# Interleaved attention heads: both streams take the query halves in one order, and half of each closing normalisation moves into the key loop

## Chip, cores and metric

One Trainium2 chip. The program runs on all 8 cores, each on one of 8 sequences, with no exchange between them. Time is device microseconds of the slowest core. The engines are named as in the profile: PE (TensorE), DVE (VectorE), ACT (ScalarE), POOL (GpSimd, which here mostly issues DMAs), SP (SyncE).

## What is computed

One hybrid layer on x of shape (8, 2048, 1024): an attention over positions of 16 heads ("attention a"), a mixture-of-experts feed-forward, a second attention with one shared key/value head of width 64, a null key and a position bias ("attention b"), and the feed-forward again, each with layernorm and residual. The change touches attention b alone. Cut to what matters there:

```python
q = (xn @ Wq).reshape(b, n, 16, 64).transpose(0, 2, 1, 3) * scale
k, v = split(xn @ Wkv)                      # shared by all 16 heads
k, v = concat([null_k, k]), concat([null_v, v])
sim = einsum('bhid,bjd->bhij', q, k)        # n = 2048 queries, n + 1 keys
bias[h, i, j] = table[i - j + (n - 1), h]   # depends on i - j alone
sim = where(causal_mask, -max, sim + bias)
out = einsum('bhij,bjd->bhid', softmax(sim), v)
out = layernorm(out.reshape(b, n, 1024) @ Wo)
```

## The kernel before

The program writes each engine's instructions in a fixed order, with semaphore waits put in by hand (`P.do`, `P.wait`); what an engine does next is what was written next.

The heads of attention b are worked by two generators, `hstream(0)` for even heads and `hstream(1)` for odd heads, which a loop (L1380 on) advances by turns, one `yield` of each. I call one turn of both a **round**. A stream's work is a list `tasks` of (head `h`, query half `qh`). A half is 1024 queries, so `soff:soff+1024` of the PSUM tensors psA (scores) and psB (output, 64 rows, and the softmax sum in row 64) belong to the stream. Keys come in blocks of 128; causality leaves `8 * (qh + 1)` blocks: 8 for the first half and 16 for the second. A step `mt` covers one key block. In the last four steps of a task (mt from 8·qh+4) the first 512 queries are masked out, and the step works on one block of 512 columns; before, it works on two. I call them **one-block** and **two-block** steps.

One step: PE writes scores, `ksrc` times `qT`, into psA (L1273); DVE adds the constant and the bias, read with a reversed step from a buffer in arC, and writes to `biased` (arA, even mt) or `biased2v` (arD, odd mt) (L1291); ACT takes the exponential into arC (L1306); PE multiplies the exponentials of the step before with the values, into psB (L1253, `emit_av(mt - 1)`).

The bias rows come from the table `tbl` in HBM (16 rows of 4095 bf16) by a DMA that POOL issues, `sw_issue` (L1211). Its source starts at element `h*4095 + 128*m + 1024*(1-qh)`, partition p reads from p elements further, 512 or 1024 elements long: 128 KB or 256 KB out of a stretch of about 1.3 or 2.3 KB. There are two buffers per stream (m even, m odd), so the load of step m+2 is issued once the addition of step m is done.

At the end of a task (the **tail**, two yields): PE adds the null key's part to psB, twice 512 columns (L1320), and makes the null scores of the next task (L1219), ACT takes their exponential (L1228); in the next yield, for each of two 512-column blocks, ACT makes the reciprocal of the sum by Ln and Exp (L1333, L1338), PE spreads it over 64 rows (L1347), DVE copies it (L1355) and multiplies (L1364) into `optT` (a view of xnT), or into `oddsl` (arA) for odd heads, from where POOL's DMA (L1371) brings it to the other half of optT. PE's, ACT's and DVE's later work stands behind these in their queues, the other stream's too.

Stream 0 takes (h, 0), (h, 1); stream 1 takes (h, 1), (h, 0). A pair of heads takes 10 + 18 yields in stream 0 and 18 + 10 in stream 1, so 28 rounds, and there are eight pairs. I call 28 rounds a **period**. Rounds 1 to 8 hold steps 0 to 7 of stream 0's first half beside steps 0 to 7 of stream 1's second half; rounds 9 and 10 stream 0's tail; rounds 11 to 26 stream 0's second half; stream 1's first tail is in rounds 17 and 18, its first half in rounds 19 to 26; rounds 27 and 28 are the tails of both.

Of the kernel before, what the change touches and what calls it, by code (L numbers as in the profile page):

```python
# [9 lines left out]
AF = mybir.ActivationFunctionType  # L10
Alu = mybir.AluOpType
# [47 lines left out]
def build_nc():  # L59
# [69 lines left out]
    P = Prog(sems)  # L129
# [16 lines left out]
    onesT = sbuf("onesT", [128, 128], BF16)  # L146
# [29 lines left out]
    psA = psA_h.ap()  # L176
# [54 lines left out]
    optT = xnT  # L231
# [855 lines left out]
    def attn_b():  # L1087
# [91 lines left out]
        def hstream(s):  # L1179
# [3 lines left out]
            vnl = vnule[64:65, :]  # L1183
            ksrc = kvb if s == 0 else kdup
            base = s * 64
            qorder = (0, 1) if s == 0 else (1, 0)
            tasks = [(h, qh) for h in range(s, 16, 2) for qh in qorder]
            swm_p = {}
            sw_marks = {}
            rbq = {}  # L1190
# [47 lines left out]
            for ti, (h, qh) in enumerate(tasks):  # L1238
# [5 lines left out]
                def emit_av(m, ti=ti, h=h, qh=qh):  # L1244
                    qc0m = max(0, m // 4 - 2 * qh)
                    par = m % 2
                    P.wait("tensor", "S", exp_d[(ti, m)])
                    if m == 0 and ti > 0:
                        P.wait("tensor", "V", rb_done_t[ti - 1])
                    lastm = 0  # L1250
                    for l in range(qc0m, 2):
                        lastm = P.do("tensor", lambda e, m=m, l=l, par=par:
                                     e.matmul(  # L1253
                            psB[0:65, soff + l * 512:soff + l * 512 + 512],
                            vtok[:, m, :],
                            etv2(s, par, l * 512, l * 512 + 512),
                            start=(m == 0), stop=False), inc="T")
                    et_free[(ti, m)] = lastm

                for mt in range(mh):  # L1260
                    qc0l = max(0, mt // 4 - 2 * qh)
                    cntl = 2 - qc0l
                    par = mt % 2
                    swsem, swm = sw_marks[(ti, mt)]
                    if mt == 0:
                        P.wait("tensor", "S", snl)
                    else:
                        P.wait("tensor", "V", stt_prev)
                    for l in range(qc0l, 2):
                        if mt == 0 and ti > 0:  # L1270
                            P.wait("tensor", "V", rbq[(ti - 1, l)])
                        P.do("tensor", lambda e, l=l, mt=mt, h=h, qh=qh:
                             e.matmul(  # L1273
                            psA[:, soff + l * 512:soff + l * 512 + 512],
                            ksrc[base:base + 64, ts(mt)],
                            qT[base:base + 64, h // 2,
                               qh * 1024 + l * 512:qh * 1024 + l * 512 + 512],
                            start=True, stop=True), inc="T")
                    tsc = P.mark("T")
                    P.wait("vector", "T", tsc)  # L1280
                    P.wait("vector", swsem, swm)
                    bbuf = biased if par == 0 else biased2v
                    P.wait("vector", "S", exp_pp)
                    if mt <= 1 and ti > 0:
                        P.wait("vector", "V", rb_done_t[ti - 1])
                    w = 512 * cntl
                    swrev = bass.AP(arC, SWBASE + s * 2048 + par * 1024
                                    + w - 1, [[10240, 128], [-1, w]])
                    vbias = P.do("vector", lambda e, qc0l=qc0l, w=w,
                                 swrev=swrev, bbuf=bbuf:  # L1290
                                 e.scalar_tensor_tensor(  # L1291
                        bbuf[:, soff + qc0l * 512:soff + 1024],
                        psA[:, soff + qc0l * 512:soff + 1024],
                        -CSTAB, swrev, op0=Alu.add, op1=Alu.add), inc="V")
                    swm_p[(ti, mt)] = vbias
                    stt_prev = vbias
                    if mt + 2 < mh:
                        sw_issue(ti, mt + 2)
                    elif ti + 1 < len(tasks):
                        sw_issue(ti + 1, mt + 2 - mh)  # L1300
                    P.wait("scalar", "V", vbias)
                    if (ti, mt - 2) in et_free:
                        P.wait("scalar", "T", et_free[(ti, mt - 2)])
                    exp_pp = exp_prev
                    exp_prev = P.do("scalar", lambda e, qc0l=qc0l, par=par,
                                    bbuf=bbuf: e.activation(  # L1306
                        etv2(s, par, qc0l * 512, 1024),
                        bbuf[:, soff + qc0l * 512:soff + 1024], AF.Exp),
                        inc="S")
                    exp_d[(ti, mt)] = exp_prev  # L1310
                    if mt > 0:
                        emit_av(mt - 1)
                    if mt == mh - 1:
                        emit_av(mt)
                    yield
                s_lastexp = P.mark("S")
                P.wait("tensor", "V", stt_prev)
                P.wait("tensor", "S", s_lastexp)
                for l in range(2):
                    P.do("tensor", lambda e, l=l, qh=qh: e.matmul(  # L1320
                        psB[0:65, soff + l * 512:soff + l * 512 + 512],
                        vnl, enl[:, qh * 1024 + l * 512:
                                 qh * 1024 + l * 512 + 512],
                        start=False, stop=True), inc="T")
                tav = P.mark("T")
                if ti + 1 < len(tasks):
                    snl = nulls_for(ti + 1)
                yield
                exq = {}
                P.wait("scalar", "T", tav)  # L1330
                for l in range(2):
                    P.wait("scalar", "S", P.mark("S"))
                    P.do("scalar", lambda e, l=l: e.activation(  # L1333
                        invw[64:65, soff + l * 512:soff + l * 512 + 512],
                        psB[64:65, soff + l * 512:soff + l * 512 + 512],
                        AF.Ln), inc="S")
                    P.wait("scalar", "S", P.mark("S"))
                    exq[l] = P.do("scalar", lambda e, l=l: e.activation(  # L1338
                        invb[64:65, soff + l * 512:soff + l * 512 + 512],
                        invw[64:65, soff + l * 512:soff + l * 512 + 512],  # L1340
                        AF.Exp, scale=-1.0), inc="S")
                P.wait("vector", "S", s_lastexp)
                if s == 1 and odd_dma:
                    P.wait("vector", "dOD", odd_dma)
                for l in range(2):
                    P.wait("tensor", "S", exq[l])
                    P.do("tensor", lambda e, l=l: e.matmul(  # L1347
                        psA[0:64, soff + l * 512:soff + l * 512 + 512],
                        onesT[64:65, 0:64],
                        invb[64:65, soff + l * 512:soff + l * 512 + 512],  # L1350
                        start=True, stop=True), inc="T")
                    trb = P.mark("T")
                    P.wait("vector", "T", trb)
                    rbq[(ti, l)] = P.do("vector", lambda e, l=l:
                                        e.tensor_copy(  # L1355
                        biased[0:64, soff + l * 512:soff + l * 512 + 512],
                        psA[0:64, soff + l * 512:soff + l * 512 + 512]),
                        inc="V")
                    P.wait("vector", "V", rbq[(ti, l)])
                    col = qh * 1024 + l * 512  # L1360
                    dstv = (optT[0:64, h // 2, col:col + 512] if s == 0
                            else oddsl[0:64, col:col + 512])
                    rb_done_t[ti] = P.do(
                        "vector", lambda e, l=l, dstv=dstv: e.tensor_tensor(  # L1364
                            dstv,
                            psB[0:64, soff + l * 512:soff + l * 512 + 512],
                            biased[0:64, soff + l * 512:soff + l * 512 + 512],
                            Alu.mult), inc="V")
                if s == 1 and ti % 2 == 1:
                    P.wait(G, "V", rb_done_t[ti])  # L1370
                    odd_dma = P.do(G, lambda e, h=h: e.dma_start(  # L1371
                        optT[64:128, h // 2, :], oddsl[0:64, :]),
                        inc="dOD", by=16)
# [269 lines left out]
```

How the kernel before makes its waits and increments, by code:

```python
            def run(e, fn=fn, sem=sem, n=by):  # L42
                fn(e).then_inc(sem, n)
# [5 lines left out]
    def wait(self, eng, sem, val=None):  # L49
        v = self.cnt[sem] if val is None else val
        if v and v > 0:
            s = self.sems[sem]
            self.ops[eng].append(lambda e, s=s, v=v: e.wait_ge(s, v))
```

## Time and profile before

| | us |
|---|---|
| median of 2 runs | 4229.44 (4215.34 to 4243.54) |
| profiled execution | 4219.18 |
| its span on the slowest core (core 3) | 4217.6 |
| spans of the eight cores | 4193.5 to 4217.6 |

| engine | busy us | share |
|---|---|---|
| PE | 3020.2 | 72% |
| ACT | 1361.2 | 32% |
| DVE | 1342.9 | 32% |
| POOL | 379.6 | 9% |

The chain that ended last lies 52% on PE, 14% each on DVE and ACT and 9% on DMA, over the whole program. The heads of attention b run from about 2253 to 3305 us of core 3's span. The page cuts the span in 40 slices; in the ten of this stage the granted clock of PE is half of full speed. Times in the rows are us from the start of a core's own span; a wait is put down to what ended it.

### The profile page before, as it was taken

To read this page: it belongs to the slowest core of one execution; us is meant where nothing else is said; L and a number is where in the kernel's file an instruction comes from. 1 tells how busy PE (TensorE), PEld (TensorE's weight loads), DVE (VectorE), ACT (ScalarE), POOL (GpSimd) and SP (SyncE) were. 2 spreads that over 40 slices of the span, in tenths; PEclk is the share of its full clock that TensorE was granted. 3 is DMA by queue.
4 is the path that set the end of the run, shared out by engine and by line. 5 is a ranking of instruction groups with operands and counts; after the bars stand their busy time and mean duration, and the time that the engine had idled before them with its cause. 6 is when DMAs were issued, how large, how long until landed. Compare 5 with 4: busy or idle time off the path is not lost.

```text
span 4217.6 us, 33171 instructions; the slowest of 8 cores (4193.5 to 4217.6 us)
## 1 busy us (share of the span) xinstructions
PE 3020.2 (72%) x10258; PEld 999.0 (24%) x10258; DVE 1342.9 (32%) x2182; ACT 1361.2 (32%) x1738; POOL 379.6 (9%) x649
## 2 busy tenths in 40 slices
PE   4568887358874498898667667776677642889888
PEld 1223121122212143343321111111111111333333
DVE  3544002220017312112434444444444485211211
ACT  3330896006970112112003344444444220211210
POOL 0000000000000000000001112222121130000000
PEclk8568555676556698999775555555555665999999
DMA  3002003951000142332314767667675300333333
GB/s 102 0 1 46 6 0 41 110 64 25 0 10 21 40 140 90 126 141 93 95 15 73 80 68 87 86 83 84 73 84 86 42 21 1 110 140 149 111 140 130
DMA packets 64721, 296.74 MB, mean 70 GB/s; under 512 B 12706, under 2 KB 12850, under 8 KB 45352
## 3 DMA queue, kind: packets, MB, share of 16 engines
q0 software_dynamic: 57168, 275.61, 34.3%
q1 hardware_dynamic: 7384, 19.01, 1.3%
q8 instruction: 90, 1.47, 0.1%
q14 instruction: 79, 0.65, 0.1%
HBM read 313.51 MB, written 29.49 MB: 81 GB/s over the span
## 4 chain that ended last, share of the span: by engine, by line
PE 52%; DVE 14%; ACT 14%; DMA 9%; issue 7%; another core or an unknown queue 3%; DVEq 1%; ACTq 0%; POOL 0%; SPq 0%; POOLq 0%
PE psA L1010 14%; DMA arC<-tbl 7%; ACT arC L798 6%; PE psA L1055 6%; PE psB L1055 5%; PE psB L741 4%; PE psA L787 3%; PE psA L1273 3%; PE psB L1253 3%; PE psB L787 3%; ACT arC L1306 2%; PE psA L1127 2%; DVE arD L1291 2%; DVE arA L1291 1%
## 5 line engine op out<-in xcount | busy, mean ns | idle before, releaser
L1010 PE MATMUL psA<-xnT,arC 128*128 128x512 bf16 x2304 | 586.6, 420 | 0.0
L1019 ACT ACTIVATE arA<-psA,b1T_s 128x512 bf16<-128x512 f32 x256 | 175.9, 687 | 881.7 <-PE psA L1010 881.7
L1253 PE MATMUL psB<-arC,arB 128*65 128x512 bf16 x640 | 349.1, 628 | 85.7 <-ACT arC L1306 84.6
L1273 PE MATMUL psA<-arA,arB 64*128 64x512 bf16 x640 | 334.5, 610 | 82.4 <-DVE arA L1291 48.8
L798 ACT ACTIVATE arC<-psA,cm 128x2048 bf16<-128x2048 f32 x128 | 251.5, 1965 | 288.0 <-PE psB L787 278.8
L1028 DVE TENSOR_TENSOR arA<-arA,psB 128x512 bf16<-128x512 bf16 x256 | 176.0, 688 | 488.1 <-ACT arA L1019 488.1
L1010 PEld LDWEIGHTS psA<-xnT,arC 128*128 128x128 bf16 x2304 | 239.3, 106 | 333.2 <-issue 121.5
L1055 PE MATMUL psA<-arB,arA 128*128 128x512 bf16 x1152 | 295.6, 379 | 12.5 <-ACT arA L1019 8.3
L1055 PE MATMUL psB<-arB,arA 128*128 128x512 bf16 x1152 | 295.6, 379 | 0.0
L1291 DVE SCALAR_TENSOR_TENSOR arD<-psA,arC 128x1024 f32<-128x1024 f32 (+1 forms) x192 | 200.5, 1045 | 224.9 <-PE psA L1273 118.4
L1211 POOL DMA_DIRECT2D arC<-tbl x384 | 206.2, 537 | 729.5 <-DVE arD L1291 360.3
L787 PE MATMUL psA<-arB,arA 64*128 64x512 bf16 x512 | 238.2, 617 | 45.7 <-ACT arC L798 28.7
L1291 DVE SCALAR_TENSOR_TENSOR arA<-psA,arC 128x1024 f32<-128x1024 f32 (+1 forms) x192 | 198.7, 1044 | 218.1 <-DMA arC<-tbl 96.4
L1306 ACT ACTIVATE arC<-arA 128x1024 bf16<-128x1024 f32 (+1 forms) x192 | 174.4, 914 | 263.9 <-DVE arA L1291 216.9
L787 PE MATMUL psB<-arB,arA 64*128 64x512 bf16 x512 | 238.4, 617 | 27.6 <-ACT arC L798 19.9
L1306 ACT ACTIVATE arC<-arD 128x1024 bf16<-128x1024 f32 (+1 forms) x192 | 175.2, 914 | 248.8 <-DVE arD L1291 216.0
L798 ACT ACTIVATE arC<-psB,cm 128x2048 bf16<-128x2048 f32 x128 | 251.8, 1967 | 9.1 <-PE psB L787 8.5
L741 PE MATMUL psB<-xnT,arC 128*128 128x512 bf16 x768 | 170.4, 386 | 116.9 <-DMA arC<-w_inT_t 116.9
L1074 DVE SCALAR_TENSOR_TENSOR stream<-psA,stream 128x512 f32<-128x512 f32 x32 | 19.9, 683 | 558.3 <-PE psA L1065 558.3
L387 PE MATMUL psB<-identb,xn_tok 128*128 128x128 bf16 x512 | 64.3, 304 | 172.7 <-DVE xn_tok L377 172.7
L808 DVE RECIPROCAL Ra<-Sa 128x128 f32<-128x128 f32 x2 | 1.9, 954 | 549.1 <-ACT arC L798 549.1
L1253 PEld LDWEIGHTS psB<-arC,arB 128*65 128x65 bf16 x640 | 64.9, 142 | 349.2 <-issue 349.2
(235 smaller groups left out, 2648.1 us busy)
## 6 DMA issues: line engine op xcount, KB each, us to landing
arC<-w_b POOLq DMA_DIRECT2D x64, 1024.0 KB, 5.2
arB<-w_b POOLq DMA_DIRECT2D x64, 1024.0 KB, 5.1
arC<-tbl POOLq DMA_DIRECT2D x256, 256.0 KB, 4.8
w_b<-W_t POOLq DMA_DIRECT2D x2, 8192.0 KB, 127.9
arC<-tbl POOLq DMA_DIRECT2D x128, 128.0 KB, 5.7
stream<-x SPq DMA_DIRECT2D x16, 512.0 KB, 22.6
arC<-ws_b POOLq DMA_DIRECT2D x8, 1024.0 KB, 5.2
arB<-ws_b POOLq DMA_DIRECT2D x8, 1024.0 KB, 5.6
```

The lines of the kernel that those rows point to most:

```text
L741: pb=pb: e.matmul(psB[:, pb * 512:pb * 512 + 512], wjbuf[:, buf, k, :], xnT[:, k, ts(lsub, 512)], start=(k == 0), stop=(k == 7)), inc="T")
L787: qt=qt, pp=pp, mc=mc, ps=ps: e.matmul(ps[:, ts(mc, 512)], xproj[base:base + 64, qsl, ts(qt)], kpack[base:base + 64, pp, ts(mc, 512)], sta ...
L798: e.activation(edst, ps[:, :], AF.Exp, bias=cm8[:], scale=0.125, accum_out=Sa[:, hh * 16 + qt: hh * 16 + qt + 1]),
L1010: e.matmul(psA[:, ts(m, 512)], w1sl(buf, m, k), xnT[:, k, ts(lc, 512)], start=(k == 0), stop=(k == 7)), inc="T")
L1019: e.activation(hid[:, e_i, m, :], psA[:, ts(m, 512)], AF.Gelu, bias=bias[0][:, bias[1]: bias[1] + 1], scale=1.0), inc="S")
L1028: "vector", lambda e, m=m, e_i=e_i: e.tensor_tensor(hid[:, e_i, m, :], hid[:, e_i, m, :], psB[:, 0:512], Alu.mult), inc="V")
L1055: dc=dc, ps=ps, pof=pof, buf=buf: e.matmul(ps[:, pof * 512:pof * 512 + 512], hid[:, e_i, hc, ts(lt4)], w2sl(buf, hc, dc), start=(e_i == 0 ...
L1211: e.dma_start(swv2(s, par, n), bass.AP(TBLh, off, [[1, 128], [1, n]])),
L1253: e.matmul(psB[0:65, soff + l * 512:soff + l * 512 + 512], vtok[:, m, :], etv2(s, par, l * 512, l * 512 + 512), start=(m == 0), stop=False ...
L1273: e.matmul(psA[:, soff + l * 512:soff + l * 512 + 512], ksrc[base:base + 64, ts(mt)], qT[base:base + 64, h // 2, qh * 1024 + l * 512:qh * ...
L1291: e.scalar_tensor_tensor(bbuf[:, soff + qc0l * 512:soff + 1024], psA[:, soff + qc0l * 512:soff + 1024], -CSTAB, swrev, op0=Alu.add, op1=Al ...
L1306: bbuf=bbuf: e.activation(etv2(s, par, qc0l * 512, 1024), bbuf[:, soff + qc0l * 512:soff + 1024], AF.Exp),
```

## The change

1. Both streams take `qh` in the order (0, 1). A period is again 28 rounds, now 10 and 18 for both streams at once.
2. At step 8·qh+4, whose first 512 queries are complete, the null part of psB's first 512 columns, and the Ln and Exp of their sum, are issued right after that step's other work; at step 8·qh+5 PE's spread, DVE's copy and DVE's multiplication of these columns.
3. The tail keeps the second 512 columns alone. The null scores of the next task stay in it, for all 1024 columns.
4. POOL's DMA of an odd head is issued after its `qh == 1` task (it was its second task, `qh == 0`); that is the last task of the head in both.

No instruction is added or removed.

```diff
-            qorder = (0, 1) if s == 0 else (1, 0)
-            tasks = [(h, qh) for h in range(s, 16, 2) for qh in qorder]
+            tasks = [(h, qh) for h in range(s, 16, 2) for qh in (0, 1)]
...
+                    if mt == 8 * qh + 4:
+                        P.do("tensor", lambda e, qh=qh: e.matmul(
+                            psB[0:65, soff:soff + 512], vnl,
+                            enl[:, qh * 1024:qh * 1024 + 512],
+                            start=False, stop=True), inc="T")
+                        tq0 = P.mark("T")
+                        P.wait("scalar", "T", tq0)
+                        P.wait("scalar", "S", P.mark("S"))
+                        P.do("scalar", lambda e: e.activation(
+                            invw[64:65, soff:soff + 512],
+                            psB[64:65, soff:soff + 512], AF.Ln), inc="S")
+                        P.wait("scalar", "S", P.mark("S"))
+                        exq0 = P.do("scalar", lambda e: e.activation(
+                            invb[64:65, soff:soff + 512],
+                            invw[64:65, soff:soff + 512], AF.Exp,
+                            scale=-1.0), inc="S")
+                    if mt == 8 * qh + 5:
+                        P.wait("tensor", "S", exq0)
+                        P.do("tensor", lambda e: e.matmul(
+                            psA[0:64, soff:soff + 512], onesT[64:65, 0:64],
+                            invb[64:65, soff:soff + 512],
+                            start=True, stop=True), inc="T")
+                        trb0 = P.mark("T")
+                        P.wait("vector", "T", trb0)
+                        P.wait("vector", "S", exp_d[(ti, mt - 2)])
+                        if s == 1 and odd_dma:
+                            P.wait("vector", "dOD", odd_dma)
+                        rbq[(ti, 0)] = P.do("vector", lambda e: e.tensor_copy(
+                            biased[0:64, soff:soff + 512],
+                            psA[0:64, soff:soff + 512]), inc="V")
+                        P.wait("vector", "V", rbq[(ti, 0)])
...
+                        ml0 = P.do("vector", lambda e, dst0=dst0:
+                                   e.tensor_tensor(
+                            dst0, psB[0:64, soff:soff + 512],
+                            biased[0:64, soff:soff + 512], Alu.mult),
+                            inc="V")
                     yield
...
-                for l in range(2):
-                    P.do("tensor", lambda e, l=l, qh=qh: e.matmul(
-                        psB[0:65, soff + l * 512:soff + l * 512 + 512],
+                P.do("tensor", lambda e, qh=qh: e.matmul(
+                    psB[0:65, soff + 512:soff + 1024],
...
-                for l in range(2):
-                    P.wait("scalar", "S", P.mark("S"))
...
+                P.wait("scalar", "S", P.mark("S"))
...
-                if s == 1 and ti % 2 == 1:
+                if s == 1 and qh == 1:
```

## Rows read from the trace of the kernel before

**Rows 1.** Chain of waits, core 3, 2253 to 3305 us: share of the stretch by line

```profile
by line: DMA arC<-tbl 28.8%; PE psA L1273 12.5%; PE psB L1253 11.5%; ACT arC L1306 8.5%; issue 8.0%; DVE arD L1291 7.4%; DVE arA L1291 5.7%; ACT arA L1338 3.1%; PE psB L1320 3.0%; ACT arD L1333 2.9%; PE psA L1219 2.7%; DVE arA L1355 1.6%; P
```

**Rows 2.** Windows, core 3: length, busy us of five engines, granted clock, DMA share, GB/s

```profile
2384.00:2515.00 131.00, 91.84 (x180) 15.59 (x180) 60.17 (x64) 55.40 (x67) 26.29 (x49) 0.50 0.70 83
...
3039.00:3170.00 131.00, 92.39 (x182) 15.55 (x181) 60.03 (x64) 57.04 (x68) 25.78 (x48) 0.50 0.70 81
```

**Rows 3.** Timeline of DVE, core 3, one period: start, us, what, idle before

```profile
2527.06 2.34 DVE L1291 SCALAR_TENSOR_TENSOR arA<-psA,arC 128x1024 f32<-128x1024 f32 x2
...
2535.82 1.22 DVE L1291 SCALAR_TENSOR_TENSOR arA<-psA,arC 128x1024 f32<-128x1024 f32 x1 [0.38 <-PE psA L1273]
...
2539.73 1.22 DVE L1291 SCALAR_TENSOR_TENSOR arD<-psA,arC 128x1024 f32<-128x1024 f32 x1 [0.73 <-PE psA L1273]
2541.27 0.69 DVE L1291 SCALAR_TENSOR_TENSOR arA<-psA,arC 128x512 f32<-128x512 f32 x1 [0.31 <-PE psA L1273]
...
2569.25 2.35 DVE L1291 SCALAR_TENSOR_TENSOR arA<-psA,arC 128x1024 f32<-128x1024 f32 x2 [0.53 <-PE psA L1273]
...
2607.64 1.22 DVE L1291 SCALAR_TENSOR_TENSOR arA<-psA,arC 128x1024 f32<-128x1024 f32 x1 [0.52 <-PE psA L1273]
...
2641.41 0.69 DVE L1291 SCALAR_TENSOR_TENSOR arD<-psA,arC 128x512 f32<-128x512 f32 x1 [2.31 <-PE psA L1273]
...
2658.03 2.34 DVE L1291 SCALAR_TENSOR_TENSOR arA<-psA,arC 128x1024 f32<-128x1024 f32 x2
```

**Rows 4.** Timelines of PE, ACT and DVE, core 3, in a tail

```profile
2516.00 1.03 PE L1320 MATMUL psB<-arA,vnule_s 1*65 1x512 bf16 x2 [1.40 <-ACT arB L1228]
...
2519.32 0.59 ACT L1333 ACTIVATE arD<-psB 1x512 f32<-1x512 f32 x1
...
2520.72 0.59 ACT L1333 ACTIVATE arD<-psB 1x512 f32<-1x512 f32 x1
...
2521.47 0.68 DVE L1355 COPY arA<-psA 64x512 f32<-64x512 f32 x1 [10.34 <-PE psA L1347]
```

**Rows 5.** Windows, core 3, rounds 2 to 6 of a period: first and last of seven

```profile
2400.00:2412.00 12.00, 12.00 (x26) 2.07 (x25) 6.49 (x7) 6.17 (x7) 3.75 (x7) 0.50 0.92 107
...
3188.00:3200.00 12.00, 11.75 (x25) 2.02 (x25) 7.49 (x7) 6.66 (x7) 3.50 (x7) 0.50 0.96 126
```

**Rows 6.** Windows, core 3, rounds 20 to 22 of a period: first and last of six

```profile
2611.00:2623.00 12.00, 8.95 (x19) 1.37 (x17) 4.68 (x4) 4.03 (x5) 1.94 (x5) 0.50 1.07 84
...
3269.00:3281.00 12.00, 10.03 (x21) 1.56 (x19) 5.13 (x5) 4.81 (x6) 2.32 (x5) 0.50 0.96 77
```

**Rows 7.** Windows, core 3, rounds 17 to 25: four of one period, one of a later

```profile
2594.00:2606.00 12.00, 6.71 (x14) 1.14 (x14) 3.89 (x6) 5.65 (x7) 1.07 (x2) 0.50 0.82 54
2608.00:2620.00 12.00, 10.14 (x21) 1.58 (x20) 5.67 (x5) 5.29 (x6) 2.87 (x6) 0.50 0.96 70
2620.00:2632.00 12.00, 6.59 (x12) 1.22 (x12) 3.87 (x5) 3.69 (x5) 2.14 (x4) 0.50 0.97 59
2632.00:2637.00 5.00, 2.99 (x6) 0.63 (x6) 2.21 (x4) 1.89 (x3) 1.49 (x3) 0.50 0.93 79
...
3025.00:3030.00 5.00, 2.27 (x4) 0.46 (x4) 1.49 (x3) 1.26 (x2) 1.07 (x2) 0.50 0.84 67
```

**Rows 8.** Windows, core 2, columns as in rows 2

```profile
2515.00:2527.00 12.00, 12.00 (x26) 1.98 (x25) 7.43 (x7) 6.73 (x8) 3.47 (x7) 0.50 0.52 131
2594.00:2606.00 12.00, 10.67 (x22) 1.75 (x22) 6.12 (x5) 5.19 (x6) 2.68 (x5) 0.50 0.91 92
2608.00:2620.00 12.00, 5.83 (x10) 1.10 (x10) 3.45 (x5) 3.13 (x5) 2.68 (x5) 0.50 0.87 49
```

**Rows 9.** L1211, core 3: landing times of loads issued 2528 to 2556, 2608 to 2627

```profile
DMA to landing us min/median/max: 3.2/4.4/6.0
...
DMA to landing us min/median/max: 5.9/9.6/11.5
```

**Rows 10.** Chain of waits in order of time, core 3, 2608 to 2643 us

```profile
2610.53 10.28 DMA arC<-tbl
```

More of the change, by code:

```diff
@@ L1314, in hstream @@
                         emit_av(mt)
+                    if mt == 8 * qh + 4:
[29 more added lines that the diff above has]
+                        P.wait("vector", "V", rbq[(ti, 0)])
+                        col0 = qh * 1024
+                        dst0 = (optT[0:64, h // 2, col0:col0 + 512] if s == 0
+                                else oddsl[0:64, col0:col0 + 512])
+                        ml0 = P.do("vector", lambda e, dst0=dst0:
[3 more added lines that the diff above has]
+                            inc="V")
                     yield
@@ L1318, in hstream @@
                 P.wait("tensor", "S", s_lastexp)
-                for l in range(2):
-                    P.do("tensor", lambda e, l=l, qh=qh: e.matmul(
-                        psB[0:65, soff + l * 512:soff + l * 512 + 512],
-                        vnl, enl[:, qh * 1024 + l * 512:
-                                 qh * 1024 + l * 512 + 512],
-                        start=False, stop=True), inc="T")
+                P.do("tensor", lambda e, qh=qh: e.matmul(
+                    psB[0:65, soff + 512:soff + 1024],
+                    vnl, enl[:, qh * 1024 + 512:qh * 1024 + 1024],
+                    start=False, stop=True), inc="T")
                 tav = P.mark("T")
@@ L1328, in hstream @@
                 yield
-                exq = {}
                 P.wait("scalar", "T", tav)
-                for l in range(2):
-                    P.wait("scalar", "S", P.mark("S"))
[L1333 to L1341, printed above, removed]
@@ L1342, in hstream @@
-                P.wait("vector", "S", s_lastexp)
[L1343 to L1368, printed above, removed]
@@ L1369, in hstream @@
-                if s == 1 and ti % 2 == 1:
+                P.wait("scalar", "S", P.mark("S"))
+                P.do("scalar", lambda e: e.activation(
+                    invw[64:65, soff + 512:soff + 1024],
+                    psB[64:65, soff + 512:soff + 1024], AF.Ln), inc="S")
+                P.wait("scalar", "S", P.mark("S"))
+                exq1 = P.do("scalar", lambda e: e.activation(
+                    invb[64:65, soff + 512:soff + 1024],
+                    invw[64:65, soff + 512:soff + 1024],
+                    AF.Exp, scale=-1.0), inc="S")
@@ new lines, in hstream @@
+                P.wait("vector", "S", s_lastexp)
+                P.wait("tensor", "S", exq1)
+                P.do("tensor", lambda e: e.matmul(
+                    psA[0:64, soff + 512:soff + 1024],
+                    onesT[64:65, 0:64],
+                    invb[64:65, soff + 512:soff + 1024],
+                    start=True, stop=True), inc="T")
+                trb = P.mark("T")
+                P.wait("vector", "T", trb)
+                rbq[(ti, 1)] = P.do("vector", lambda e: e.tensor_copy(
+                    biased[0:64, soff + 512:soff + 1024],
+                    psA[0:64, soff + 512:soff + 1024]), inc="V")
@@ new lines, in hstream @@
+                P.wait("vector", "V", rbq[(ti, 1)])
+                col = qh * 1024 + 512
+                dstv = (optT[0:64, h // 2, col:col + 512] if s == 0
+                        else oddsl[0:64, col:col + 512])
+                rb_done_t[ti] = P.do(
+                    "vector", lambda e, dstv=dstv: e.tensor_tensor(
+                        dstv,
+                        psB[0:64, soff + 512:soff + 1024],
+                        biased[0:64, soff + 512:soff + 1024],
+                        Alu.mult), inc="V")
```

## The prediction

> **What bounds the kernel now.** The chain of waits of the stage comes first [rows 1]: 28.8% of these 1052 us lie on the transfers of the bias table, PE's two lines of steps hold 24.0%, DVE's additions 13.1%, the exponentials 8.5%. The windows by period come second [rows 2]: a period takes 131.0 us, and in it PE is busy 92, DVE 60, ACT 55 us and the DMA engines 70% of the time, so no engine is full over a whole period. The clock is granted at 0.50, the level of 1.2 GHz, in all of the stage, and I leave it there.
>
> DVE's timeline then divides the period [rows 3]. Rounds 1 to 4 take 2541.27 - 2527.06 = 14.2 us; rounds 5 to 10, with stream 0's tail, 28.0; rounds 11 to 18, with stream 1's tail, 38.4; from stream 1's step 0 of round 19 to its last addition 33.8; the tail of both 2658.03 - 2641.41 = 16.6. Sum 131.0. Where nothing else binds, a round of two two-block steps is PE's: 2539.73 - 2535.82 = 3.91 us, and PE is busy 12.00 of 12 us in the windows of rounds 2 to 6 [rows 3, 5].
>
> The windows of one sort of round are what the argument rests on. In rounds 2 to 6 core 3 moves 107 to 134 GB/s, mean 121 over seven periods, with PE full [rows 5]. In rounds 20 to 22 it moves 74 to 84, mean 79 over six periods, with the DMA engines at 96% or more and PE at 74 to 84% [rows 6]. Landing goes with it: median 4.4 us there, 9.6 here, and the chain waits 10.28 us for one load [rows 9, 10]. The demand is the larger in rounds 2 to 6. What differs is where in the table the two streams read. By `off`, in rounds 1 to 8 stream 1's source lies 4095 - 1024 = 3071 elements, 6142 bytes, behind stream 0's. In rounds 19 to 26 it is 4095 elements, 8190 bytes, two short of 8 KiB, for every pair of loads. A load reads 128 overlapping rows out of 1.3 or 2.3 KB, so it falls on few places of the memory, and I read the slow rounds as both streams falling on the same ones.
>
> **The change part by part.** *Order of halves.* Both streams now issue loads of the same (qh, m), one head apart: 4095 elements apart in all 48 loads of a period, against some 16 before. This is the term that decides. A period has 32 loads of 256 KB and 16 of 128 KB, as before. At 79 GB/s a large one takes 262 KB / 79 = 3.3 us [rows 6]. Small ones move at 79 and 67 GB/s near the end of such a stretch (four periods, mean 77), 1.7 us each, and at 59 earlier, 2.2 us [rows 7]; I take 2.0. Sum of one period: 32 x 3.3 + 16 x 2.0 = 138 us. To this comes the time in which the queue runs dry. In a tail the streams have two loads each under way and issue none. Between the last issue and the next lie the 12.9 us worked out below; four loads under way cover some 6 of them, so 7 us twice, 14 us. Period 152 us, 21 more than now.
>
> Bounds of this term. Below: core 2 alone in such rounds, its partner asking little, moves 92 GB/s [rows 8], 2.85 us a large load; with 1.7 for small ones the period is 91 + 27 + 14 = 132, as now. Above: cores 2 and 3 together move 49 + 70 = 119 GB/s when both are in such rounds, while core 2 had 131 for itself in rounds 2 to 6 with core 3 in its tail [rows 4, 7, 8]. Core 3's single loads in rounds 17 to 19 also get only 54 GB/s while core 2 has 92 [rows 7, 8]. So the two share something. If 119 is all they ever have, a core has 60: 4.4 and 2.2 us a load, 140 + 35 + 14 = 189 us. I take 79, measured on the slowest core with its partner partly in the same state.
>
> From the Trainium skill, "HBM Reference", first sections: the two cores of a pair share one HBM domain of about 716 GB/s. The trace agrees that pairs share, but 119 GB/s is far below that figure, so bandwidth as such would leave the change free of cost. "DMA: Bandwidth & Descriptors", section "Latency and other measured facts", tells of row pitches at large powers of two that halve a copy's rate, and of a few KiB of padding that restore it, the cause being inferred there. Taken over to 8190 bytes, which no figure there covers, half of 131 would be an estimate of 66 GB/s, 4.0 us a large load and about 175 us a period; the trace's 79 decides.
>
> *Tails.* A period had one tail of stream 0, one of stream 1, one of both; now it has two of both, each shorter. ACT's Ln and Exp of one block take 2520.72 - 2519.32 = 1.40 us and stand four in a row; two leave, 2.8 us. Of two null products, 1.03 us, one leaves in each stream, together about 0.9 [rows 4]. 16.6 - 3.7 = 12.9 us. DVE's copy and product of the first block (0.68 each [rows 4]) leave too, but ran beside ACT.
>
> *What moves into the loop.* Four times a period, ACT gets 1.40 us more at step 8qh+4, PE 0.5 us at each of two steps, DVE two operations of 0.68 us. Nothing is added in sum. ACT's Ln waits for PE's null product; the other stream's exponential stands behind it. DVE's copy waits for PE's spread; the other stream's addition stands behind it, and behind that its next scores and, on POOL's queue, its next load. With no cover I put at most 1.5 us on each, 6 us a period. In the forecast case it is covered by the wait for loads, since these are one-block rounds and the buffers are late anyway: 0. POOL's own order and the odd heads' DMA stay where they were in a period; its landing is now asked for five rounds later instead of a tail.
>
> *Sum.* 8 x (152 - 131) = +168 us. The profiled execution took 4219.18, so 4387 us. The median of the runs shown, 4229.44, is 0.2% above that execution.
>
> **Rivals.** *No conflict: faster.* If the slow rounds come from something other than the 8190 bytes (the partner core, or the odd heads' first halves), both streams now have it no worse than rounds 2 to 6. Then: rounds 1 to 4 14.2; twelve more two-block rounds at 3.91, 46.9; eight rounds of two one-block steps at about 2.6 (four products of 0.54 us on PE, a landing of 3.2 us at best over two rounds [rows 9]), 20.8; inserts 6; tails 2 x 12.9 = 25.8. Sum 113.7, 8 x 17.3 = 138 less: 4081 us. For it: the single loads of rounds 17 to 19 are slow with no second load of their own core beside them. Against: those of rounds 2 to 6 are fast while the partner is active in part, and small loads alone get only 79 [rows 7].
>
> *Partial: within 2%.* Loads land in 5 to 6 us throughout, neither state. Two-block rounds then take 4.2 us, one-block rounds 3.3: 67 + 26 + 6 + 26 = 125 us, 4171 us. The same outcome follows from 92 GB/s: 132 us, 4227 us. The sign turns where a large load takes about 2.8 us, that is 94 GB/s.
>
> *The pair is the bound: much slower.* Both cores of a pair read 8190 bytes apart all the time; at 119 GB/s for both the period is 189 us, 4683 us, and with 140 for both (3.75 and 1.87 us a load) 164 us, 4483 us. For it: the rows of both cores at 2608 us. Against: while one is in its tails the other has more.
>
> **How the numbers follow.** About 2% is what a measurement can tell from no change, here 84 us. Chances: loads at about the 79 GB/s measured, 0.42; pair-bound, from about 4480 on, 0.16; partial or 92 GB/s, 0.22; no conflict, 0.20. The likeliest gives 4387 us, its own range 4310 to 4480. The range reaches into the others, from 4100, which leaves out about half of the fast case, to 4520, which leaves out half of the pair-bound one: 0.18 outside. Faster by over 2%: 0.20; within: 0.22; slower: 0.58.
>
> **What would show it.** Right: GB/s of the stage near 70 in every window, DMA share over 0.9, landing median 8 us or more, the chain with over 45% on the table's transfers, PE busy about 60% of a period; ACT's four Ln and Exp of a tail become two; both streams' tails side by side twice a period; a period of about 152 us. Wrong: landing stays at 4 to 5 us, PE is full in rounds 11 to 22; then the period falls to 114 and the tails' gain is seen. If DVE's waits for PE's spread in the loop exceed 1.5 us each, the inserts were priced too low.

## The result, and the profile after

| | before | changed |
|---|---|---|
| median | 4250.37 us (10 runs) | 4383.03 us (11 runs) |
| profiled execution | 4219.18 us | 4367.12 us |
| its span on the slowest core | 4217.6 us | 4365.6 us (core 2) |

The ratio is 1.0328, 95% interval 1.0272 to 1.0385: slower. The forecast was 4387 us, 20 above the profiled execution. The ratios leave out executions in which one die ran at a lower clock; the medians hold them, and where a profiled execution below was such a one, the span given is that of the other die.

The first view is again the chain of waits of the stage, which now runs from about 2253 to 3440 us, core 2.

```profile
by line: DMA arC<-tbl 61.0%; issue 7.9%; DVE arD L1290 7.4%; DVE arA L1290 3.8%; ACT arC L1305 3.1%; PE psB L1252 2.7%; PE psA L1218 2.4%; PE psA L1272 2.0%; ACT arA L1371 1.6%; ACT arD L1367 1.5%; PE psB L1357 1.5%; ACT arB L1227 1.4%; ACT
```

Where the table's loads held 28.8% of the chain [rows 1] they hold 61.0%, and PE's two lines of steps (L1272 and L1252 now) fell from 24.0% to 4.7%. Everything else of the kernel is as it was: PE is busy 3018.4 us in the whole span, before 3020.2.

The windows say the same by period. The columns are those of [rows 2]; first core 2, then both cores of a pair over the same 400 us.

```profile
2700.00:2850.00 150.00, 95.28 (x185) 16.38 (x185) 60.32 (x65) 58.09 (x69) 26.32 (x49) 0.50 0.86 73
...
3000.00:3150.00 150.00, 95.29 (x185) 16.25 (x184) 60.33 (x65) 57.89 (x68) 26.34 (x49) 0.50 0.91 72
```

```profile
core 3: us, PE busy (x) PEld busy (x) DVE busy (x) ACT busy (x) POOL busy (x), PEclk, DMA share, GB/s
2600.00:3000.00 400.00, 257.68 (x503) 43.99 (x503) 164.85 (x174) 157.78 (x185) 70.49 (x132) 0.50 0.75 73
```

```profile
core 2: us, PE busy (x) PEld busy (x) DVE busy (x) ACT busy (x) POOL busy (x), PEclk, DMA share, GB/s
2600.00:3000.00 400.00, 256.98 (x497) 43.69 (x496) 161.36 (x171) 154.76 (x181) 70.36 (x131) 0.50 0.87 73
```

PE does the same 92 to 96 us of work a period, but in some 149 us instead of 131; the loads bring 73 GB/s where they brought 81 to 83. The clock stays at 0.50. The landing of a load, for core 2 between 2600 and 3000 us, has a median of 9.8 us, that of the slow rounds before (9.6) and over twice that of the fast ones (4.4) [rows 9]:

```profile
DMA to landing us min/median/max: 3.5/9.8/13.6
```

DVE's timeline gives the period in parts, answering [rows 3]. The rows are the first addition of round 1, of round 5, the last one ahead of the first tail, the first of round 11, of round 23, the last ahead of the second tail, and round 1 of the next period.

```profile
2724.16 2.34 DVE L1290 SCALAR_TENSOR_TENSOR arA<-psA,arC 128x1024 f32<-128x1024 f32 x2
...
2744.29 0.69 DVE L1290 SCALAR_TENSOR_TENSOR arA<-psA,arC 128x512 f32<-128x512 f32 x1 [0.54 <-DMA arC<-tbl]
...
2758.17 0.69 DVE L1290 SCALAR_TENSOR_TENSOR arD<-psA,arC 128x512 f32<-128x512 f32 x1 [2.31 <-PE psA L1272]
...
2771.14 2.34 DVE L1290 SCALAR_TENSOR_TENSOR arA<-psA,arC 128x1024 f32<-128x1024 f32 x2
...
2792.82 1.23 DVE L1290 SCALAR_TENSOR_TENSOR arA<-psA,arC 128x1024 f32<-128x1024 f32 x1 [2.15 <-DMA arC<-tbl]
2795.82 1.22 DVE L1290 SCALAR_TENSOR_TENSOR arA<-psA,arC 128x1024 f32<-128x1024 f32 x1 [1.78 <-DMA arC<-tbl]
2798.96 1.22 DVE L1290 SCALAR_TENSOR_TENSOR arD<-psA,arC 128x1024 f32<-128x1024 f32 x1 [1.92 <-DMA arC<-tbl]
...
2841.95 0.69 DVE L1290 SCALAR_TENSOR_TENSOR arA<-psA,arC 128x512 f32<-128x512 f32 x1 [2.05 <-PE psB L1252]
...
2860.09 0.69 DVE L1290 SCALAR_TENSOR_TENSOR arD<-psA,arC 128x512 f32<-128x512 f32 x1 [2.41 <-DMA arC<-tbl]
...
2873.06 2.34 DVE L1290 SCALAR_TENSOR_TENSOR arA<-psA,arC 128x1024 f32<-128x1024 f32 x2
```

| part of a period | us |
|---|---|
| four two-block rounds | 20.1 |
| four one-block rounds | 13.9 |
| tail | 13.0 |
| twelve two-block rounds | 70.8 |
| four one-block rounds | 18.1 |
| tail | 13.0 |
| sum | 148.9 |

A round of two two-block steps takes 70.8 / 12 = 5.9 us, against PE's 3.91 [rows 3], and the bracket in the middle rows names why: each addition waits 1.8 to 2.2 us for its load. This is a period from the middle of the stage. The first two took longer in both kernels, by DVE's timeline 171.1 and 156.6 us here and 139.9 and 135.5 before, and the five behind them 148 to 151 here and 131 to 133 before. Together with a shorter last period this makes the 148 us by which the spans differ.

In a tail of both streams, ACT's pair of Ln and Exp stands twice in a row instead of four times, as the timeline of ACT shows, and the whole tail is 16.6 - 13.0 = 3.6 us shorter [rows 3, 4]. That gain is real and is not seen in the total.

```profile
2719.21 0.59 ACT L1367 ACTIVATE arD<-psB 1x512 f32<-1x512 f32 x1
2719.89 0.62 ACT L1371 ACTIVATE arA<-arD 1x512 bf16<-1x512 f32 x1
2720.60 0.59 ACT L1367 ACTIVATE arD<-psB 1x512 f32<-1x512 f32 x1
2721.28 0.62 ACT L1371 ACTIVATE arA<-arD 1x512 bf16<-1x512 f32 x1
```

### The profile page after: what moved, and what is told of

Same layout as the page of the kernel before. It is cut to its first block, busy times and chain, and to the rows that moved or that the text cites. A ratio compares the mean times of both kernels' runs of the same rounds, so it can differ in the third digit from the quotient of the medians.

```text
span 4365.6 us, 33096 instructions; the slowest of 8 cores (4342.7 to 4365.6 us)
## 1 busy us (share of the span) xinstructions
PE 3018.4 (69%) x10119; PEld 1000.7 (23%) x10258; DVE 1343.2 (31%) x2182; ACT 1363.2 (31%) x1738; POOL 379.9 (9%) x649
## 4 chain that ended last, share of the span: by engine, by line
PE 45%; DMA 18%; DVE 14%; ACT 12%; issue 8%; another core or an unknown queue 2%; DVEq 1%; ACTq 0%; POOL 0%; SPq 0%; POOLq 0%
DMA arC<-tbl 17%; PE psA L1010 13%; ACT arC L798 6%; PE psA L1055 5%; PE psB L1055 5%; PE psB L741 4%; PE psA L787 3%; PE psB L787 2%; DVE arD L1290 2%; PE psA L1127 2%; DVE arA L1290 1%; ACT arA L1019 1%; DVE bnst L349 1%; DVE arA L1028 1%
## 5 line engine op out<-in xcount | busy, mean ns | idle before, releaser
L1272 PE MATMUL psA<-arA,arB 64*128 64x512 bf16 x640 | 328.4, 603 | 235.3 <-DVE arA L1290 132.9
L1252 PE MATMUL psB<-arC,arB 128*65 128x512 bf16 x640 | 345.1, 621 | 126.7 <-ACT arC L1305 126.2
L1272 PEld LDWEIGHTS psA<-arA,arB 64*128 64x128 bf16 x640 | 46.5, 102 | 502.1 <-issue 502.1
```

What stands on the lines that cost most here:

```text
L1252: e.matmul(psB[0:65, soff + l * 512:soff + l * 512 + 512], vtok[:, m, :], etv2(s, par, l * 512, l * 512 + 512), start=(m == 0), stop=False ...
L1272: e.matmul(psA[:, soff + l * 512:soff + l * 512 + 512], ksrc[base:base + 64, ts(mt)], qT[base:base + 64, h // 2, qh * 1024 + l * 512:qh * ...
```

## Experiments

Three theories had to be told apart. A: two streams whose sources lie 8190 bytes apart disturb each other's loads. B: the simultaneous order of halves makes the queue late wherever the sources lie. C: the two cores of a pair together are the bound, by bytes. "Profiled span" below is that of the slowest core of the profiled execution.

### The distance alone: rows of the table 5119 elements apart

```diff
-    TBLh = dscr("tbl", [NHEAD, 4095])
+    TBLh = dscr("tbl", [NHEAD, 5119])
...
-        P.do(G, lambda e: e.dma_start(TBL, tblsb), inc="dT", by=16)
+        P.do(G, lambda e: e.dma_start(TBL[:, 0:4095], tblsb), inc="dT", by=16)
...
-                off = h * 4095 + 128 * m + 1024 * (1 - qh)
+                off = h * 5119 + 128 * m + 1024 * (1 - qh)
```

> The changed kernel, with the bias table's rows 5119 elements apart instead of 4095 (the same 4095 are written and read). Both streams' loads then lie 10238 bytes apart instead of 8190; all instructions stay. Theory A (the distance of 8190 bytes between the two streams' sources makes the loads slow): loads land in 4 to 5 us, the period falls from about 149 us to 114 to 125 us, the time to 4080 to 4170 us. Theory B (the simultaneous order of halves and its evenly placed demand make the queue late, wherever the sources lie): no change, 4360 us within 1%. Theory C (the two cores of a pair together are the bound, by bytes): no change either.

Measured: median 4069.47 us, ratio to the kernel before 0.9636 (0.9551 to 0.9720), profiled span 4052.5. Against the changed kernel's span that is 313 us less, with nothing altered but addresses in HBM, and somewhat less than the 4080 to 4170 us that theory A gave. The chain of the stage, the windows over 114 us, and the landing of all loads, on its slowest core:

```profile
by line: PE psB L1252 32.6%; PE psA L1272 29.0%; issue 5.4%; ACT arC L1305 4.4%; DVE arA L1290 3.5%; PE psA L1218 3.4%; DVE arD L1290 2.7%; ACT arA L1371 2.2%; ACT arD L1367 2.1%; PE psB L1357 2.1%; PE psB L1315 2.0%; ACT arA L1227 2.0%; AC
```

```profile
2595.00:2709.00 114.00, 94.66 (x189) 16.43 (x188) 61.05 (x66) 58.82 (x69) 26.85 (x50) 0.50 0.55 96
```

```profile
DMA to landing us min/median/max: 3.1/3.8/8.1
```

The work of one period, which now takes 112 us by DVE's timeline, fits in one window of 114 us, the loads move 96 GB/s at a DMA share of 0.55, and they are gone from the first places of the chain. B and C both said that nothing would change; both fall as the cause of the loss. That pairs share something (below) is another matter.

### The same in the kernel before: the slow rounds move

The same three lines in the kernel before.

> The kernel before, with the table's rows 5119 elements apart. In rounds 19 to 26 the streams are then 5119 elements apart, in rounds 1 to 8 5119 - 1024 = 4095 elements, the distance that rounds 19 to 26 had. Theory A: the slow rounds move from 19 to 26 (33.8 us before, about 28 now) to rounds 1 to 8 (28 with the tail of 9 and 10, about 38 now); total within 2% of the kernel before. Theory B or C: rounds 1 to 8 stay fast and 19 to 26 slow, and nothing changes.

Measured: median 4199.24 us, ratio 0.9925 (0.9868 to 0.9981). The total hardly moves, the place does. The rows are DVE's timeline of one period: round 1, round 5, round 11, round 19 of stream 1, and the last addition of round 26.

```profile
2530.07 2.34 DVE L1291 SCALAR_TENSOR_TENSOR arA<-psA,arC 128x1024 f32<-128x1024 f32 x2
...
2549.71 0.69 DVE L1291 SCALAR_TENSOR_TENSOR arA<-psA,arC 128x512 f32<-128x512 f32 x1 [1.62 <-DMA arC<-tbl]
...
2586.27 2.36 DVE L1291 SCALAR_TENSOR_TENSOR arA<-psA,arC 128x1024 f32<-128x1024 f32 x2 [0.53 <-PE psA L1273]
...
2622.94 1.23 DVE L1291 SCALAR_TENSOR_TENSOR arA<-psA,arC 128x1024 f32<-128x1024 f32 x1 [0.52 <-PE psA L1273]
...
2646.13 0.69 DVE L1291 SCALAR_TENSOR_TENSOR arD<-psA,arC 128x512 f32<-128x512 f32 x1 [2.31 <-PE psA L1273]
```

| rounds | rows at 4095 [rows 3] | rows at 5119 |
|---|---|---|
| 1 to 10 | 42.2 us | 56.2 us |
| 11 to 18 | 38.4 us | 36.7 us |
| 19 to 26 | 33.8 us | 23.2 us |

The shift is larger than was expected for rounds 19 to 26 (about 28 us). In rounds 1 to 8 the streams are now 4095 elements apart, and it is they that are slow: windows and landing below are first of these rounds, then of rounds 19 to 26.

```profile
2538.00:2550.00 12.00, 8.81 (x19) 1.43 (x17) 5.17 (x5) 4.23 (x4) 2.14 (x4) 0.50 1.01 73
2550.00:2562.00 12.00, 4.89 (x10) 0.78 (x8) 2.46 (x4) 2.31 (x3) 1.61 (x3) 0.50 1.02 56
2625.00:2637.00 12.00, 12.00 (x25) 2.02 (x24) 7.22 (x8) 7.22 (x8) 3.85 (x8) 0.50 0.84 119
```

```profile
DMA to landing us min/median/max: 9.1/10.7/13.1
DMA to landing us min/median/max: 3.1/3.9/5.3
```

Rounds 20 to 22 had 79 GB/s [rows 6] and have 119, with PE full. Other periods show the same: in every period but the first, a window of 12 us in rounds 3 to 6 has 67 to 74 GB/s, and in six periods one in rounds 20 to 22 has 101 to 119.

### Order alone, tails alone

The order alone is the kernel before with `for qh in (0, 1)`.

> The kernel before with the order of halves alone changed: both streams take (h, 0), (h, 1); the tails stay whole. Theory A: the loads bind as in the changed kernel, and the longer tails (3.7 us each, two a period) are partly covered by loads under way: 4365 to 4430 us. A rival in which the order costs nothing and the inserts in the loop cost the time: 4160 to 4230 us.

Measured: median 4375.43 us, ratio 1.0358 (1.0281 to 1.0434), profiled span 4362.9, against 4365.6 of the whole change. Its chain:

```profile
by line: DMA arC<-tbl 56.8%; issue 8.2%; DVE arD L1290 7.1%; DVE arA L1290 3.5%; PE psB L1252 3.3%; ACT arC L1305 3.0%; PE psB L1319 2.6%; PE psA L1218 2.5%; ACT arA L1337 2.5%; ACT arD L1332 2.3%; PE psA L1272 2.1%; DVE arA L1354 1.8%; ACT
```

The order makes the whole loss. The tails that the change shortens by 3.6 us each bring nothing beside it: a period from 2728 us takes 148.6 us with whole tails, against 148.9 with the halved ones. The loads for the next task are under way during a tail, and what the tail gives up is waited for in the rounds.

The tails alone are the changed kernel with the old `qorder` (and the odd heads' DMA after every second task).

> The changed kernel with the old order of halves: only half of each tail moves into the loop. Theory: of a period the double tail loses 3.7 us and two single ones 1.9 us each, 7.4 us; the four inserts give back 0 to 6 us. 8 x (1.4 to 7.4) = 11 to 59 us less than before, 4160 to 4208 us beside a kernel before of 4219. A rival in which the inserts delay the other stream by more than 1.5 us each: slower than before, over 4230 us.

Measured: median 4192.10 us, ratio 0.9947 (0.9904 to 0.9989), profiled span 4189.4, 28 us less than before: 3.5 us a period. With the old order, moving half the tails into the loop is a small gain of about half a per cent, inside the range that was expected.

### How far apart is far enough

The changed kernel with other row distances, and with the transfers nearly taken out.

```diff
-    TBLh = dscr("tbl", [NHEAD, 4095])
+    TBLh = dscr("tbl", [NHEAD, 8191])      # 4223 and 4607 in the next two
```

> The changed kernel with the table's rows 8191 elements apart: the streams' sources are 16382 bytes apart, two bytes short of twice 8 KiB. If the place inside a stretch of 8 KiB decides, the loads are slow again: about 4360 us, landing about 10 us. If only nearness decides (the further apart, the better), it is as fast as with 5119: 4050 to 4090 us.

> The changed kernel with rows 4223 elements apart: 8446 bytes, 254 more than 8 KiB. A large load covers about 2.3 KB, so the two streams' stretches still overlap for the most part in their place inside 8 KiB. If any overlap costs in proportion, slow with a small gain: 4250 to 4360 us. If the coincidence has to be nearly exact: fast, 4050 to 4120 us.

> The changed kernel with rows 4607 elements apart: 9214 bytes, 1022 more than 8 KiB, about half of a large load's stretch. In proportion to the overlap: about halfway, 4150 to 4250 us. If 1 KiB apart is enough: 4050 to 4120 us.

```diff
-                          e.dma_start(swv2(s, par, n),
-                                      bass.AP(TBLh, off, [[1, 128], [1, n]])),
+                          e.dma_start(swv2(s, par, 16),
+                                      bass.AP(TBLh, off, [[1, 128], [1, 16]])),
```

> The changed kernel with each load cut to 16 elements per partition (32 bytes instead of 1 or 2 KB; the addition reads what else is in the buffer, so the bias is left out). As many loads are issued, waits and order stay. It shows the stage with the transfer nearly gone. If with 5119 nothing of the transfer is left on the path, it takes the same, within 1% of 4069 us; if the transfer still costs there, 3970 to 4030 us. If the wait is the issue itself and not the bytes, about 4360 us.

| row distance, elements | bytes | beyond a multiple of 8 KiB | landing, median us | profiled span, us |
|---|---|---|---|---|
| 4095 (changed kernel) | 8190 | -2 | 10.0 | 4365.6 |
| 4223 | 8446 | 254 | 9.8 | 4362.6 |
| 4607 | 9214 | 1022 | 6.9 | 4204.1 |
| 5119 | 10238 | 2046 | 3.8 | 4052.5 |
| 8191 | 16382 | -2 | 9.1 | 4309.4 |
| 4095, 16 elements each | 8190 | -2 | 2.7 | 4047.9 |

The landing is that of all 384 loads on the slowest core; each span is that of one execution. The kernel of the last row leaves the bias out; it shows a floor.

Twice the distance is nearly as bad as the distance: the place inside 8 KiB decides and not nearness. (Rows 6143 apart, below, lie 4094 bytes beyond a multiple of 8 KiB and are fast, so the place inside 4 KiB doesn't decide.) At 254 bytes there is no gain; the small gain that I allowed for it did not come. That row is no clean test of a small offset, though: the next step's source lies 256 bytes further, so at 8446 bytes a stream's load of step m comes within 2 bytes, inside 8 KiB, of the other stream's load of step m+1, which can be under way beside it. At 1022 bytes, where about half of a large load's stretch still coincides, about half of the loss is gone, and at 2046 all of it: the kernel with hardly a byte to move is 4.6 us faster than the one with rows 5119 apart. Its windows show the floor, PE busy 83% of the time:

```profile
2500.00:2800.00 300.00, 250.21 (x497) 43.13 (x496) 160.34 (x169) 153.97 (x180) 70.74 (x133) 0.50 0.10 4
```

### What the change is worth when the loads are out of the way

Rows 6143 elements apart keep the streams of either order at different places; and the new order with whole tails, rows at 5119.

> The kernel before with the table's rows 6143 elements apart. Seen inside 8 KiB the streams' sources are then 4094 bytes apart in rounds 19 to 26, 2046 in rounds 1 to 8 and 1538 in rounds 11 to 16, so none coincide. Theory: all rounds at PE's pace; the rounds after 18 lose their waits (33.8 us to about 26) and rounds 11 to 18 some 5 us: about 12 us a period, 8 x 12 = 96 less, 4120 us, and the tails and the order of the change are worth what then still lies between this and the changed kernel with such rows, 30 to 60 us. If the waits of the kernel before had another source: 4200 us or more.

> The changed kernel with rows 6143 elements apart: 4094 bytes inside 8 KiB in all rounds, the furthest that two places can be. Theory: the same as with 5119 (2046 bytes), 4069 us within 0.5%, since there the transfer was off the path already.

> The changed order with the whole tails of the kernel before, rows 5119 elements apart. Against the changed kernel with the same rows (4069 us) it shows what moving half the tails is worth when loads bind nothing: two tails of 3.7 us a period less 0 to 6 us for the inserts, 8 x (1.4 to 7.4): 4080 to 4128 us. If the inserts eat the gain: 4069 us or less.

| kernel | profiled span, us | ratio to before (interval) |
|---|---|---|
| before, rows at 6143 | 4144.3 | 0.9775 (0.9757 to 0.9792) |
| changed order, whole tails, rows at 5119 | 4106.1 | 0.9689 (0.9668 to 0.9710) |
| changed, rows at 5119 | 4052.5 | 0.9636 (0.9551 to 0.9720) |
| changed, rows at 6143 | 4052.8 (slowest of cores 0 to 3) | 0.9628 (0.9571 to 0.9685) |

Executions of the kernel before that were timed beside these took 4239.07 to 4242.46 us, and the same kernel with rows at 6143 took 4143.67 to 4145.82. Setting its rows apart is thus worth some 95 us (the ratio 0.9775 says the same); the profiled span of 4217.6 us is from another session and would make it 73. I had forecast 96. The changed kernel gains 313 us by its rows at 5119.

Two differences are left between spans of one session: 38 us from before at 6143 to the changed order with whole tails, and 53 us from there to the whole change at 6143. They are not the price of the order and of the tails alone, since loads still bind in part. DVE waited 70.1 us for loads in the kernel before at 6143 and 98.5 us in the one with whole tails at 5119, against 16.1 us in the changed kernel at 5119 and 1.7 us with 16 elements a load. What the tails and inserts do by themselves is read from DVE's timeline. The rows are the first and last addition of four one-block rounds, first with the inserts (16 elements a load), then without them (whole tails, rows at 5119):

```profile
2598.90 0.69 DVE L1290 SCALAR_TENSOR_TENSOR arA<-psA,arC 128x512 f32<-128x512 f32 x1 [0.30 <-PE psA L1272]
...
2612.15 0.69 DVE L1290 SCALAR_TENSOR_TENSOR arD<-psA,arC 128x512 f32<-128x512 f32 x1 [2.31 <-PE psA L1272]
```

```profile
2980.97 0.69 DVE L1290 SCALAR_TENSOR_TENSOR arA<-psA,arC 128x512 f32<-128x512 f32 x1 [0.30 <-PE psA L1272]
...
2991.66 0.69 DVE L1290 SCALAR_TENSOR_TENSOR arD<-psA,arC 128x512 f32<-128x512 f32 x1 [2.31 <-PE psA L1272]
```

The four rounds take 13.3 us with the inserts and 10.7 without, so the inserts cost 2 x 2.6 = 5.2 us a period where no load hides them. Two halved tails give back 2 x 3.6 = 7.2 us. The net gain is 2 us a period, 16 us in all; the rest of the 53 us lies in load waits that are gone, and why whole tails have more of them at the same distance is not shown. The best version is the change with its table's rows moved apart; it beats both kernels.

The kernel before with rows at 6143 keeps 12.1% of its chain on the loads:

```profile
by line: PE psB L1253 19.3%; PE psA L1273 18.6%; DMA arC<-tbl 12.1%; ACT arC L1306 9.9%; issue 7.7%; DVE arD L1291 6.9%; DVE arA L1291 5.3%; PE psB L1320 3.4%; PE psA L1219 3.1%; DVE arA L1355 3.1%; ACT arA L1338 2.8%; ACT arD L1333 2.6%; P
```

Its rounds 11 to 16 are 1538 bytes apart, so that large stretches of 2.3 KB still overlap, but they hold little of the rest: in the two periods from 2618 to 2858 us no addition of these rounds waits for a load, and five of the six that do wait are in the last one-block rounds. What makes those loads late is open.

## The prediction, step by step

- **What bounds the stage** was read rightly: a stage with no full engine, in which one sort of round was held up by loads at 79 GB/s while another, rounds 2 to 6, ran at PE's pace [rows 5, 6]. The demand isn't larger in rounds 2 to 6, as the prediction has it: rounds 20 to 22 hold nothing but two-block steps and ask for at least as much a round. That only strengthens the argument.
- **The distance of 8190 bytes as the cause** was an inference from one sort of round. Five other row distances, and the slow rounds that moved, show it.
- **The loads' price.** Sum: 3.3 us a large load, 2.0 a small one, 14 us dry, 152 us. Measured: 148.9 in a middle period. The window below, of rounds 12 to 22 on core 2, has 83 GB/s, so a large load takes 262 / 83 = 3.2 us; the same rounds of four other periods have 80 to 82 GB/s, 3.2 to 3.3 us. The one-block rounds give (13.9 + 18.1) / 16 = 2.0 us for a small one. Which term holds the missing 3 us is not shown. That 4387 came within 20 us of 4367 is in part luck. The mean of 79 GB/s leaves out the same rounds of the first two periods, which had 51 and 67; with them it is 74, and the same sum gives about 4445 us. And the sum takes eight equal periods, where the first two are longer and the last is shorter.

```profile
2780.00:2840.00 60.00, 39.44 (x78) 6.19 (x76) 23.71 (x20) 20.07 (x19) 10.20 (x19) 0.50 1.02 83
```

- **The upper bound of that term**, 119 GB/s for a pair, was too low: both cores of one pair move 73 each, 146 together, over 400 us. The 119 were read over 12 us in which core 2 was in its one-block rounds.
- **The tails**, 12.9 us, measured 13.0, and their gain was hidden behind loads, as the sum had it.
- **The inserts** at 0 were about right here: over the stage DVE waited 3.7 us in all for PE's spread (L1332) and 4.8 us for ACT's Exp (L1326), PE 14.5 us for that Exp, and a period takes no longer than with the order alone, 148.9 against 148.6 us. Without loads in the way they cost 5.2 us a period, close to the 6 of the rival's sum.
- **The signs named beforehand** were a median landing of 8 us or more (9.8), over 45% of the chain (61.0%), PE at about 60% (63%) and GB/s near 70 (65 to 77); the DMA share was to be over 0.9 and was 0.84 to 0.91 on core 2 and 0.75 on core 3.
- **The rival "no conflict"**, 4081 us, is not what this change does, but it is what it does once the rows lie elsewhere: 4052.5. Its terms hold. Its period of 113.7 us measured 112.2: the one-block rounds with their inserts 26.6 (26.8 in the sum), twelve two-block rounds 45.5 (46.9), the tails 25.9 (25.8). Most of what is left comes from the first two periods: the sum starts from 131 us for all eight of the kernel before, and these took 139.9 and 135.5.

The Trainium skill, "DMA: Bandwidth & Descriptors", section "Latency and other measured facts", has a few KiB of padding restoring a rate that 192 bytes did not, for row pitches from 512 KiB up. The runs agree in kind: 254 bytes brought nothing here and 2046 all, at a distance of 8 KiB for which that page has no figure.

## What to carry to other kernels

When two streams read HBM at once, work out the distance of their source addresses in each phase before changing their order; phases that move fewer bytes with busier DMA engines are the sign to look for. A reordering that makes work symmetric can turn a conflict that was rare into a constant one, and 2 KB of padding per row decided here between -4% and +3%, where 256 bytes did nothing. The shorter tails were worth nothing while the load queue was the bound. And a price read from two spans is that of one part only if nothing else changed with it: here the timeline gives the inserts 5.2 us a period, where the spans (7.2 - 53 / 8) would have said under 1.

## What was not expected of the hardware

- Loads of 128 overlapping rows from the same stretch of 1.3 or 2.3 KB run at PE's pace in two streams 2046 bytes apart (landing 3.8 us, 96 GB/s at a share of 0.55), and take 10.0 us when both read at the same place inside 8 KiB; nearly the same at 8190 and 16382 bytes (10.0 and 9.1 us).
- The relief grows with the offset: about half at 1022 bytes, all at 2046 in the changed kernel. None came at 254, where the loads of neighbouring steps coincide.
- The DMA share is a poor measure of how near the engines are to their limit: 0.86 at 73 GB/s and 0.55 at 96 GB/s with the same loads.
- Open: what in the memory the streams share, and how much of it the other core of a pair adds. In the kernel before, single loads were slow while the partner core was in such rounds [rows 7, 8]; no run here changes one core alone. Open too is why loads 2046 bytes apart still cost 98.5 us of waits with whole tails (landing 4.7 us) and 16.1 with halved ones (3.8 us).
